# A four-layer graph network with the three-part value split read in place, one more compare per head on ScalarE, and new engine orders

### What does this kernel compute?

```python
def reference(x, adj, ...):                       # x (8, 1024, 128) fp32; adj (8, 1024, 1024) of 0/1, about 0.2% ones
    h = relu(layernorm(x)); x = x + L0(h, adj)    # two attention layers: 8 heads of 32, then one of 128
    h = relu(layernorm(x)); x = x + L1(h, adj)
    h = relu(layernorm(x)); x = x + L2(h, adj)
    h = relu(layernorm(x)); x = x + L3(h, adj)
    return x

def _L0_gnn_ref(x, adj, W1, a1, W2, a2):
    h = jnp.einsum('bnf,hfd->bhnd', x, W1)
    f1 = jnp.einsum('bhnd,hd->bhn', h, a1[:, :D])
    f2 = jnp.einsum('bhnd,hd->bhn', h, a1[:, D:])
    e = jax.nn.leaky_relu(f1[..., :, None] + f2[..., None, :], ALPHA)
    e = jnp.where(mask[:, None, :, :], e, NEG)
    hp = jax.nn.elu(jnp.einsum('bhij,bhjd->bhid', jax.nn.softmax(e, axis=-1), h))
    ...                                           # heads side by side, then the same with one head of 128 (W2, a2)

def _L3_gnn_ref(features, adj, kernel_1, bias_1, ..., kernel_2, bias_2, ...):
    w = _masked_row_softmax(adjT)                 # 1 / degree where adjT is 1
    region = batch_norm(w @ features @ kernel_1 + bias_1)
    return batch_norm(w.T @ region @ kernel_2 + bias_2)
```

### What does the change do?

1. The three parts of a value no longer have a tile of their own. The high part is the upper 16 bits of each fp32 value, read in place as every second bf16 element; the rest (value minus high part) goes to an fp32 tile, whose upper 16 bits are the middle part; the low part is the last difference in bf16. The parts are thus cut, not rounded. ScalarE's steps `cut1`, `cut2`, `gcut1`, `gcut2` are gone, and VectorE makes the two subtractions one after the other.
2. Since matmuls now read the values in place, the tile of the values has one more head's width, the values of head h lie in slot h + 1, and the results of head h are drained to slot h.
3. `DVE_CMP` is 4: of a head's eight compares four are on VectorE and four on ScalarE.
4. The orders of all four engines are new.

```diff
@@ -53,42 +53,41 @@
     pe="""
-A mask 0, A mask 1, A mask 2, L tp 2, A mask 3, L proj 2, L bc 2, L rows 2, L mean 2, A mask 4, L wt 2 0,
-L wt 2 1, L wt 2 2, L wt 2 3, A mask 5, A mask 6, A mask 7, A head 0 0, A head 0 1, A head 1 0,
-A head 1 1, A head 2 0, L tp 3, A head 2 1, A head 3 0, L proj 3, L bc 3, A head 3 1, L wt 3 0, L wt 3 1,
-L wt 3 2, L wt 3 3, A head 4 0, A head 4 1, A head 5 0, A head 5 1, A head 6 0, L tp 4, A head 6 1,
+A mask 0, A mask 1, L tp 2, A mask 2, L proj 2, L bc 2, L rows 2, L mean 2, A mask 3, L wt 2 0, L wt 2 1,
+L wt 2 2, L wt 2 3, A mask 4, A mask 5, A mask 6, A mask 7, A head 0 0, A head 0 1, L tp 3, A head 1 0,
+A head 1 1, L proj 3, A head 2 0, L bc 3, A head 2 1, A head 3 0, L wt 3 0, A head 3 1, L wt 3 1,
+L wt 3 2, A head 4 0, L wt 3 3, A head 4 1, A head 5 0, A head 5 1, A head 6 0, A head 6 1, L tp 4,
 L gproj, A head 7 0, A head 7 1, L gagg 0, L gagg 1, L gagg 2, A tp 1 0, L gagg 3, L gagg 4, L gagg 5,
-L gagg 6, L gagg 7, A tp 1 1, A proj 1, A bc 1, L gstat, L gq, A rows 1, A mean 1, L gout, C tr 0,
+L gagg 6, L gagg 7, A tp 1 1, A proj 1, A bc 1, L gstat, A rows 1, L gq, L gout, C tr 0, A mean 1,
 A wt 1 0, A wt 1 1, C tr 1, A wt 1 2, C tr 2, A wt 1 3, C tr 3, C tp 0, C tr 4, C proj 0, C rows 0,
-C tr 5, C mean 0, C tr 6, C tr 7
+C tr 5, C tr 6, C tr 7, C mean 0
 """,
     act="""
-L ln 2 0, A cut2 0, A sel 0, C conv 0, L ln 2 1, A mask 0, L lin 2, A mask 1, A cut1 1, L tp 2, A mask 2,
-L proj 2, L rows 2, L arg 2, L mean 2, C conv 1, A cut2 1, A mask 3, A sel 1, L out1 2, A mask 4,
-A mask 5, L post3 2 0, A mask 6, L post3 2 1, A mask 7, L ln 3 0, A head 0 0, L ln 3 1, A head 0 1,
-A sel 2, A head 1 0, L lin 3, A head 1 1, A sel 3, L tp 3, A head 2 0, A head 2 1, A sel 4, L proj 3,
-A head 3 0, L arg 3, A sel 5, L out1 3, A head 3 1, L post3 3 0, C conv 2, C conv 3, L post3 3 1,
-A head 4 0, A head 4 1, A sel 6, L ln 4 0, L ln 4 1, A sel 7, A head 5 0, L lin 4, A head 5 1, C conv 4,
-A head 6 0, L tp 4, C conv 5, L gproj, A head 6 1, L gcut1 0, A comb3 0, L gcut2 0, A head 7 0,
-A head 7 1, L gagg 0, L gagg 1, L gagg 2, L gagg 3, A tp 1 0, L gagg 4, C conv 6, A comb3 1, L gagg 5,
-A tp 1 1, L gagg 6, L gagg 7, A proj 1, C ln 0 0, L gcut1 1, L gcut2 1, C conv 7, A rows 1, A arg 1,
-L gstat, L gq, C ln 0 1, L gout, C tr 0, C tr 1, C lin 0, C tr 2, A mean 1, A out1 1, C tr 3, C tp 0,
-A post3 1 0, C proj 0, A post3 1 1, C tr 4, C rows 0, C arg 0, C tr 5, C tr 6, C cut1 0, C tr 7,
+L ln 2 0, A sel 0, L ln 2 1, A mask 0, L lin 2, L tp 2, L proj 2, L rows 2, A mask 1, L arg 2, C conv 0,
+L mean 2, C conv 1, A mask 2, A sel 1, L out1 2, A mask 3, A mask 4, L post3 2 0, A mask 5, L post3 2 1,
+A mask 6, L ln 3 0, C conv 2, A mask 7, L ln 3 1, L lin 3, A head 0 0, A head 0 1, A sel 2, L tp 3,
+A head 1 0, A sel 3, L proj 3, A head 1 1, A head 2 0, L arg 3, A head 2 1, A sel 4, C conv 3,
+A head 3 0, A sel 5, C conv 4, A head 3 1, L out1 3, L post3 3 0, A head 4 0, C conv 5, A head 4 1,
+L post3 3 1, A sel 6, A head 5 0, A sel 7, L ln 4 0, L ln 4 1, A head 5 1, A head 6 0, L lin 4, L tp 4,
+A head 6 1, L gproj, A comb3 0, A head 7 0, A head 7 1, C conv 6, L gagg 0, L gagg 1, L gagg 2, A tp 1 0,
+L gagg 3, C conv 7, L gagg 4, A comb3 1, L gagg 5, A tp 1 1, L gagg 6, L gagg 7, A proj 1, A rows 1,
+C ln 0 0, A arg 1, L gstat, L gq, L gout, A mean 1, C ln 0 1, C tr 0, C lin 0, C tr 1, C tr 2, A out1 1,
+C tr 3, C tp 0, A post3 1 0, C proj 0, A post3 1 1, C tr 4, C rows 0, C arg 0, C tr 5, C tr 6, C tr 7,
 C mean 0
 """,
     dve="""
-A cut2 0, L ln 2 0, L ln 2 1, A val 0 1, L lin 2, A sel 0, L rows 2, A cut1 1, L rng 2, L arg 2, L val 2,
-L wt 2 0, L wt 2 1, A cut2 1, L wt 2 2, L wt 2 3, A sel 1, L post2 2 0, L post2 2 1, L post3 2 0,
-L post3 2 1, L ln 3 0, L ln 3 1, L lin 3, A sel 2, A sel 3, A sel 4, L rng 3, L arg 3, L val 3, L wt 3 0,
-L wt 3 1, L wt 3 2, L wt 3 3, A sel 5, L post2 3 0, L post2 3 1, L post3 3 0, L post3 3 1, L ln 4 0,
-L ln 4 1, A sel 6, L lin 4, A sel 7, A comb1 0, A comb2 0, L gcut1 0, A comb3 0, L gcut2 0, A comb1 1,
-A comb2 1, A comb3 1, C ln 0 0, C ln 0 1, A rows 1, L greg, A rng 1, L gcut1 1, A arg 1, L gcut2 1,
-A val 1, A wt 1 0, A wt 1 1, C lin 0, A wt 1 2, L gend, A wt 1 3, A post2 1 0, A post2 1 1, C rows 0,
+A cut2 0, L ln 2 0, L ln 2 1, L lin 2, A sel 0, A val 0 1, L rows 2, L rng 2, L arg 2, L val 2, L wt 2 0,
+L wt 2 1, L wt 2 2, L wt 2 3, A cut1 1, A cut2 1, L post2 2 0, L post2 2 1, L post3 2 0, L post3 2 1,
+L ln 3 0, L ln 3 1, L lin 3, A sel 1, A sel 2, A sel 3, L rng 3, L arg 3, L val 3, L wt 3 0, L wt 3 1,
+A sel 4, L wt 3 2, L wt 3 3, A sel 5, A comb1 0, L post2 3 0, L post2 3 1, L post3 3 0, L post3 3 1,
+A sel 6, L ln 4 0, L ln 4 1, L lin 4, A sel 7, A comb2 0, L gcut1 0, A comb3 0, L gcut2 0, A comb1 1,
+A comb2 1, A comb3 1, L greg, L gcut1 1, C ln 0 0, A rows 1, A rng 1, A arg 1, L gcut2 1, A val 1,
+A wt 1 0, A wt 1 1, C ln 0 1, C lin 0, A wt 1 2, A wt 1 3, L gend, A post2 1 0, A post2 1 1, C rows 0,
 C rng 0, A post3 1 0, C arg 0, A post3 1 1, C val 0 0, C cut1 0, C degrees
 """,
     pool="""
-L rng 2, A sel 0, A sel 1, A sel 2, A sel 3, A sel 4, L rng 3, A sel 5, A sel 6, C a8 0, C a8 1, C a8 2,
-C a8 3, C a8 4, A rng 1, C a8 5, C a8 6, C a8 7, A sel 7, C rng 0
+A sel 0, L rng 2, A sel 1, A sel 2, L rng 3, A sel 3, A sel 4, A sel 5, A sel 6, C a8 0, C a8 1, C a8 2,
+C a8 3, C a8 4, C a8 5, A rng 1, A sel 7, C a8 6, C a8 7, C rng 0
 """)
...
@@ -117,7 +116,7 @@
     HT = NT // 2
-    DVE_CMP = 5
+    DVE_CMP = 4
     TURNS = (B - 2) // 2
...
@@ -204,8 +203,8 @@
-        VF = NT * H * 2 * E
-        early.vf = sb("early_vf", [P, VF + VF * 3 // 2], F32)
+        VF, VS = NT * H * 2 * E, NT * (H + 1) * 2 * E
+        early.vf = sb("early_vf", [P, VS + VF + VF // 2], F32)
         early.Dn = sb("early_dn", [P, NT * H * E], F32)
...
@@ -234,8 +233,19 @@
-        Vf0 = early.vf[:, 0:VF].rearrange("p (t h c) -> p t h c", t=NT, h=H)
-        V0 = early.vf[:, VF:].bitcast(BF16).rearrange("p (t h q c) -> p t h q c", t=NT, h=H, q=3)
+        def upper(ap):
+            return ap.bitcast(BF16).rearrange("p (t n two) -> p t n two", t=NT, two=2)[:, :, :, 1]
+        values0, rest0 = early.vf[:, 0:VS], early.vf[:, VS:VS + VF]
+        slots0 = values0.rearrange("p (t h c) -> p t h c", t=NT, h=H + 1)
+        Vf0, S0 = slots0[:, :, 1:, :], slots0[:, :, 0:H, :]
+        R0 = rest0.rearrange("p (t h c) -> p t h c", t=NT, h=H)
+        hi0 = upper(values0).rearrange("p t (h c) -> p t h c", h=H + 1)[:, :, 1:, :]
+        mid0 = upper(rest0).rearrange("p t (h c) -> p t h c", h=H)
+        low0 = early.vf[:, VS + VF:].bitcast(BF16).rearrange("p (t h c) -> p t h c", t=NT, h=H)
+        V0 = (hi0, mid0, low0)
         D0 = early.Dn[:, :].rearrange("p (t h c) -> p t h c", t=NT, h=H)
...
@@ -246,23 +256,23 @@
         early.ring = early.M[:, :, :, :].rearrange("p g t n -> p (g t n)").bitcast(F32).rearrange("p (r n) -> p r n", n=N)
         late.ring = late.rings[:, :, :]
         late.ex = late.rings[:, 0, :]
-        late.split = late.rings[:, 1:3, :].rearrange("p r n -> p (r n)").bitcast(BF16)[:, 0:NT * 3 * F]\
-            .rearrange("p (t q f) -> p t q f", t=NT, q=3)
+        late.rest = late.rings[:, 1, :]
+        late.low = late.rings[:, 2, 0:N // 2].bitcast(BF16).rearrange("p (t f) -> p t f", t=NT)
         late.hT = late.hTs[:, :]
         late.V1 = late.Hn[:, :].rearrange("p (t c) -> p t c", t=NT)
         late.U1 = late.Un[:, :].rearrange("p (t c) -> p t c", t=NT)
         late.Hin = late.Un[:, 0:N].rearrange("p (t f) -> p t f", t=NT)
         late.O1 = late.On[:, :].rearrange("p (t c) -> p t c", t=NT)
         late.ex1 = late.ex.rearrange("p (t c) -> p t c", t=NT)
-        V3 = late.split
-        Vf3 = late.ex1
+        Vf3, R3 = late.ex1, late.rest.rearrange("p (t f) -> p t f", t=NT)
+        V3 = (upper(late.ex), upper(late.rest), late.low)
         region = late.O1
...
@@ -574,18 +584,6 @@
-            def cut1(g, k):
-                wait(early, g, "v_full", k + 1)
-                nc.scalar.activation(V0[:, :, :, 0, part_of(k)], Vf0[:, :, :, part_of(k)], ACT.Copy)\
-                    .then_inc(early.S["v_hi"], 1)
-            def cut2(g, k):
-                wait(early, g, "v_rest", k + 1)
-                nc.scalar.activation(V0[:, :, :, 1, part_of(k)], Vf0[:, :, :, part_of(k)], ACT.Copy)\
-                    .then_inc(early.S["v_mid"], 1)
             def sel(g, h):
...
@@ -608,7 +606,7 @@
                 wait(early, g, "slot_full", k + 1)
-                nc.scalar.activation(Vf0[:, HT * f:HT * (f + 1), h, :],
+                nc.scalar.activation(S0[:, HT * f:HT * (f + 1), h, :],
                                      early.mps[:, k % 2, 0:HT * 2 * E].rearrange("p (t c) -> p t c", t=HT),
...
@@ -643,19 +641,6 @@
-            def gcut1(g, k):
-                if k == 0:
-                    wait(late, g, "gen_free", USE[4]["proj"] + 2)
-                else:
-                    wait(late, g, "g_full", 1)
```

(53 more changed lines are left out.)

### What did one profiled run look like?

The page is one execution under the profiler, slowest core; times in us unless marked ns, Lnnn a source line. Parts: engine busy times, 40 slices in busy tenths (PEclk is TensorE's granted clock), DMA queues, the critical chain, the costliest instruction groups (busy, mean ns, idle before and its releaser), DMA issues.

```text
span 1895.6 us, 51927 instructions
## 1 busy us (share of the span) xinstructions
PE 1565.8 (83%) x21652; PEld 1323.4 (70%) x21652; DVE 1413.1 (75%) x2531; ACT 918.4 (48%) x1788; POOL 197.6 (10%) x171
## 2 busy tenths in 40 slices
PE   1685799897999698988999698979989798964777
PEld 1485588876887488867997498758986588754622
DVE  3587789958996699958995799858995899555113
ACT  4553645546553745555563655464554654222213
POOL 1021011110102010201002010201111110000000
PEclk9897899998999899898999899989999899987666
DMA  5001000110020000110021001110020000000063
GB/s 159 23 25 46 10 15 25 47 34 23 3 69 35 13 13 25 47 34 23 3 69 35 14 13 33 38 34 23 12 60 12 1 2 14 12 1 12 1 190 89
DMA packets 43633, 63.47 MB, mean 33 GB/s; under 512 B 4096, under 2 KB 29952, under 8 KB 43392
## 3 DMA queue, kind: packets, MB, share of 16 engines
q1 hardware_dynamic: 43392, 60.03, 10.7%
HBM read 47.39 MB, written 12.58 MB: 32 GB/s over the span
## 4 chain that ended last, share of the span: by engine, by line
PE 48%; DVE 30%; issue 13%; ACT 6%; DMA 1%; SPq 0%; POOL 0%; DVEq 0%; POOLq 0%; ACTq 0%
PE early_mps L1193 10%; PE late_gen L1228 8%; PE early_mps L1176 7%; PE late_gen L1286 5%; PE early_mps L1228 5%; DVE early_m L904 5%; PE early_gen L1140 4%; DVE late_ring L923 3%; DVE early_m L911 2%; PE late_gen L1264 2%; PE early_gen L1228 2%; DVE xres L997 1%; DVE early_hn L932 1%; DVE late_on L984 1%; DVE early_vf L893 1%
## 5 line engine op out<-in xcount | busy, mean ns | idle before, releaser
L1193 PE MATMUL early_mps<-early_vf,early_m 128*128 128x66 bf16 x12288 | 408.0, 195 | 41.1 <-ACT early_vf L611 26.3
L1193 PEld LDWEIGHTS early_mps<-early_vf,early_m 128*128 128x128 fp8e4 x12288 | 403.7, 99 | 48.7 <-issue 47.7
L1176 PE MATMUL early_mps<-early_vf,ADJ 128*128 128x264 bf16 x1536 | 204.3, 295 | 79.3 <-DVE early_vf L893 74.7
L1228 PE MATMUL late_gen<-late_hn,late_ring 128*128 128x129 f32 x2048 | 232.8, 276 | 24.3 <-DVE late_ring L923 24.3
L1228 PEld LDWEIGHTS late_gen<-late_hn,late_ring 128*128 128x128 f32 x2048 | 229.9, 192 | 28.1 <-DVE late_ring L923 18.3
L904 DVE TENSOR_SCALAR early_m<-early_fb,early_nf 128x1024 fp8e4<-128x1024 f32 x320 | 236.8, 806 | 16.5 <-issue 10.3
L1176 PEld LDWEIGHTS early_mps<-early_vf,ADJ 128*128 128x128 fp8e4 x1536 | 153.7, 101 | 125.2 <-issue 83.3
L597 ACT ACTIVATE early_m<-early_fb,early_bigf 128x1024 uint8<-128x1024 f32 x192 | 206.2, 1139 | 29.1 <-PE early_mps L1193 25.5
L923 DVE SCALAR_TENSOR_TENSOR late_ring<-late_ht,late_fac,ADJ 128x1024 f32<-128x1024 f32 x128 | 155.7, 1275 | 3.2 <-PE late_gen L1228 3.2
L911 DVE TENSOR_TENSOR early_m<-early_m,ADJ 128x1024 uint32<-128x1024 uint32 x128 | 151.8, 1228 | 2.3
L448 POOL PARTITION_BROADCAST early_fb<-early_rows x64 | 90.4, 1412 | 480.5 <-DVE early_m L911 467.7
(11 more groups left out here) (229 smaller groups left out, 2339.3 us busy)
## 6 DMA issues: line engine op xcount, KB each, us to landing
adj_in<-in_adj SPq DMA_DIRECT2D x64, 512.0 KB, 4.0
xres<-in_x SPq DMA_DIRECT2D x8, 512.0 KB, 4.2
x_dram<-xres SPq DMA_DIRECT2D x8, 512.0 KB, 5.1
gt_dram<-late_hn SPq DMA_DIRECT2D x8, 512.0 KB, 3.0
early_vf<-gt_dram SPq DMA_DIRECT2D x16, 256.0 KB, 4.4
out<-ADJ SPq DMA_DIRECT2D x16, 256.0 KB, 3.9
early_fb<-in_L_a SPq DMA_DIRECT2D x3, 128.0 KB, 5.3
WX<-in_L_W SPq DMA_DIRECT2D x2, 128.0 KB, 5.1
```

The costliest lines, as they stand in the source:

```text
L1176: last = nc.tensor.matmul(early.mps[:, i % 2, 0:H * E], AT[:, g.par, j, i * P:(i + 1) * P], V0[:, j, :, q, E:2 * E], start=(j == 0 and q = ...
L1193: last = nc.tensor.matmul(early.mps[:, k % 2, i * 2 * E:(i + 1) * 2 * E], early.M[:, h % 2, j, (HT * f + i) * P:(HT * f + i + 1) * P], V0[ ...
L1228: last = nc.tensor.matmul(banks[b][:, c:c + E1], tile[:, i * P:(i + 1) * P], st.V1[:, j, :], start=(j == 0 and i == tiles[0]), stop=(j == ...
```

### What were the times without the change?

| what | value |
|---|---|
| time, median of 3 runs | 1895.65 us (1895.5 to 1896.34) |
| time of the profiled execution | 1897.49 us |
| its span | 1895.6 us |
| TensorE matmul busy | 1565.8 us, 83% |
| TensorE weight load busy | 1323.4 us, 70% |
| VectorE busy | 1413.1 us, 75% |
| ScalarE busy | 918.4 us, 48% |
| GpSimd busy | 197.6 us, 10% |
| chain that ended last | PE 48%, DVE 30%, issue 13%, ACT 6% |
| granted TensorE clock, mean | 0.902 of full speed |

### What happened to the run time?

New time over old: 0.9952, so close to no change.

The changed kernel took 1886.8 us (median of 5 runs, 1886.63 to 1888.89) against 1895.65 us (1895.5 to 1899.5, 5 runs): a ratio of 0.9952, 95% interval 0.9937 to 0.9966. It is faster by about 9 us, where 32 us were forecast.

A forecast was written before the change was run, and what follows sets the result against it. TensorE was taken to bound most of a graph and the value split one short stretch; 34 - 10 + 8 = 32 us gained gave 1864 us, range 1838 to 1886.

The forecast's parts named there:

- 34 us from the split: Value splits of layers 0 and 4, read in place: 22.9 us before the masks plus 11 us before layer 4's aggregation.
- 10 us lost by the compare: Heads' masks, 6.7 us against 6.4 us per head on TensorE: some 0.6 us exposed for two heads of each graph.
- 8 us from the order and from the work that VectorE is spared: Heads on TensorE: new order and relieved VectorE win 8 us of the 26.3 us that heads wait for drains.
- The first values are ready 2.86 us earlier in each graph: Layer 0's split: VectorE's idle 2.14 and 0.72 us for ScalarE's copies go, 22.9 us over 8 graphs, all on the path.
- Strided streams into TensorE cost nothing: Value parts read by TensorE's matmuls: every second bf16 element streams without loss, so no term in the sum.
- a halved rate: Strided value parts stream at half rate, head matmuls go from 408.0 to 680 us, kernel about 2140 us; called unlikely.
- Layer 4's split gives the 11.1 us: Layer 4, before the aggregation: a wait of the same kind as layer 0's, 11.1 us, should nearly vanish, giving 11 us.

### Why was the prediction wrong?

**Main cause of the result.** The changed kernel took 1886.8 us, 0.48% less than before, since reading the upper halves in place ends the ping-pong before the first masks, in which VectorE waited for a copy by ScalarE before each of its two subtractions: with the split alone, in the old order and with five compares on VectorE, the ratio was 0.9933, or 12.7 us of 1895.65. It would have been more, had the strided reads not made TensorE's mask matmuls 9.4 us longer. The compare and the order together added nothing to it. On top of the split, the fourth compare on ScalarE cost 11.9 us (0.9933 to 0.9996), and the new order, on top of both, gave 8.3 us back (0.9996 to 0.9952). The changed kernel and the split alone are too close to be ranked (intervals 0.9937 to 0.9966 and 0.9916 to 0.995).

The forecast was 34 us from the split, 10 us lost by the compare, 8 us from the order and from the work that VectorE is spared. Measured one after the other they are 12.7, 11.9 and 8.3 us: 21 of the 23 missing us are the split's. Step by step:

1. *The first values are ready 2.86 us earlier in each graph, 22.9 us in all.* Right in mechanism, a little large. With the split alone, TensorE's wait for the last subtraction of layer 0's first split fell by 19.4 us, from 74.7 to 55.3: 2.5 to 2.7 us in six of the eight graphs, less in the other two. In the changed kernel it was 51.4 us; the last 4 us came with the new order.
2. *Strided streams into TensorE cost nothing; a halved rate is the unlikely way to a much slower kernel.* Wrong, by all or nothing: the cost lay between. A mask step of 24 matmuls with 264 columns, two of three streams strided, took 3.20 us where packed it had taken 3.03 us. The mask matmuls of a launch became 9.4 us longer with the split alone, 10.2 us in the changed kernel, and 11.0 us when only the storage was made strided. With the split alone and all reads packed they were 201.6 us busy in place of 213.7, and the whole ratio was 0.9876; but in that run the heads' matmuls were 10.2 us shorter as well, which is not the stride's doing, so the price in the whole time is about 10 us as an estimate from the busy times, not a measurement. The heads' matmuls, 66 columns each, showed no cost: 384 of them in a row took 12.08 us before and 12.06 us with the split in place. Why the narrow ones are spared is open.
3. *Layer 4's split gives the 11.1 us that its aggregation waits.* Wrong. With the split in place and nothing else changed this wait was 12.3 us. The row named VectorE's last subtraction as releaser, and I took the ScalarE copies ahead of it as its cause; yet in seven of eight graphs VectorE had no idle time before either subtraction of that split; TensorE waited for VectorE to come to them. Only in the last graph, where it idled 1.12 us, did the wait fall, by 2.2 us. The 3.9 us of the changed kernel are not the split's doing: with the compare moved and the old order kept the wait was 3.3 us, with the new order and five compares on VectorE 5.1 us. With the new order a wait of 9.0 us came up before the last matmuls of layer 4.
4. *The fourth compare on ScalarE costs about 10 us, since a head's mask comes later.* The direction and the path were right, the size came out by luck. With the order kept, the heads waited 22.4 us more, 13.8 us for VectorE's ANDs, which finish a head's mask, and 8.5 us for ScalarE's drains of the heads' PSUM banks, which stand behind the longer block of compares. Twice the forecast, but 14.4 us of waits in layers 2 to 4 fell at the same time, and the whole kernel took 11.9 us more.
5. *The new order and the relief of VectorE give 8 us, out of the heads' wait for their drains.* The order gave 8.3 us on top of split and compare, by more than the forecast path, so this size is luck too. It took the heads' wait for drains from 39.0 to 2.0 us, that of layers 2 and 3 from 17.2 to 5.0 us and the masks' from 55.2 to 51.4 us. It paid with 25 us more for the ANDs, 9 us at the end of layer 4 and 6 us in the transposes (53.1 to 59.2 us). The wait for the ANDs comes from VectorE's list, in which comb1, a step on the results of the first four heads, stands ahead of the later compares: with comb1 put back behind them it fell from 44.2 to 15.1 us, layer 4's wait rose from 3.9 to 45.4 us, and the ratio was 0.9983.

The steps that failed are thus the second, a term put at nothing that took 9 to 10 us, and the third, 11 us that did not come.

The Trainium skill, "SBUF — State Buffer", section "Door 1: The DMA port swizzle", states that consecutive accesses within one 16-byte line run at full bandwidth, with strides of up to 8 bf16 elements free. By that rule these streams, with a stride of two, cost nothing. The mask step of 3.18 us with nothing but the storage made strided, against 3.03 us packed, says otherwise for a matmul's moving operand of 264 columns, and the measurement decides; for VectorE's reads the rule agrees with this case (2355 ns strided, 2356 packed).

### What carries over to other kernels?

Before a wait is put down to the operation ahead of its releaser, look whether the releaser's own engine idled: the split of layer 0 had 2.14 and 0.72 us of idle time before its subtractions and gave 19.4 of the forecast 22.9 us, the one that layer 4's aggregation waits for had none in seven of eight graphs and gave nothing there. A layout that saves copies on a side engine is paid on the engine that reads it most; price the reader by one instruction of it, since 0.17 us a step on the busiest engine, 9.4 us a launch, stood against 19.4 us of shorter wait. Where VectorE is 75% busy, moving one of its steps turned one wait of TensorE into another in these runs, so the whole time has to be measured and not the wait. And a run that takes a cost away should be looked through for what else it took away: with all reads packed, the heads' matmuls became shorter by as much as the masks'.

### What did the hardware show that was not expected?

- A bf16 stream with every second element read, 264 columns wide, slows 24 matmuls (16 of them strided) from 3.03 to between 3.18 and 3.20 us, some 9 to 11 ns for each strided matmul of about 126 ns. Matmuls of 66 columns showed no such cost (384 in a row took 12.08 us packed, 12.06 us with two of three strided).
- ScalarE's copy from fp32 to bf16 of 2112 elements takes 2.03 us when it writes packed and 2.77 us when it writes every second element; VectorE reads either at the same speed (2356 and 2355 ns for 2112 elements).
- VectorE's subtraction of two 1024-element tensors in layer 4's second split took 2.05 us while GpSimd was casting, against 1.22 us in the first split, when it wasn't; the two timelines of the kernel after:

```profile
767.32 1.22 DVE L986 TENSOR_TENSOR late_ring<-late_ring 128x1024 f32<-128x1024 f32 x1
...
792.07 2.05 DVE L986 TENSOR_TENSOR late_ring<-late_ring 128x1024 f32<-128x1024 f32 x1
```

```profile
791.32 1.73 POOL L480 CAST ADJ<-ADJ 128x1024 fp8e4<-128x1024 bf16 x1 [0.24 <-POOL ADJ L480]
```

GpSimd's cast took 1.73 us there, and 1.04 us where VectorE ran nothing beside it. That one slows the other is read from their overlap in time. That the two engines hold each other up agrees with the Trainium skill, "SBUF — State Buffer", section "SBUF: two separate sides", by which they share a pair of ports. No run here took this collision away, so its share of the 9.0 us wait at the end of layer 4 stays open.
